# Layer 1 mixer: taps from clipped PSUM, mean square from layer 0's variance, last normalise on ScalarE, dt clipped ahead of softplus

### Which function is being tuned?

```python
xn = clip(norm_scale * (x * rsqrt(mean(x*x) + 1e-6)), -60000, 60000)
xc = causal_depthwise_conv(xn, conv_w, taps=4) + conv_b
xc = xc * sigmoid(xc)
dt_raw, v, gate_raw = split(xc @ in_proj_w, 3)
dt   = clip(softplus(dt_raw + dt_bias), 0.001, 2.0)
v_in = rope(v) * dt
L    = clip(cumsum_in_chunks_of_64(-dt), -20, 0); L_st = L - max(L)
chunk_out = exp(L_st) * cumsum(exp(-L_st) * v_in)      # then carries across chunks
out  = (head_mix(final) * sigmoid(gate_raw)) @ out_proj_w
x    = layernorm(x + out)                              # no weight, no bias
```

### Which lines change?

Seven edits. (1) The normalised rows are no longer copied from PSUM to SBUF (`xn_t`): VectorE clips them in PSUM against bounds divided by the norm's weight, the weight is folded into the taps, and ScalarE's first tap and VectorE's three others read PSUM; the bank is drained by the last tap. (2) The mean square is worked out once for all tiles from the variance of layer 0's last LayerNorm, which GpSimd copies into a spare column of `xres` in layer 0; the stage that took the statistics of every sequence is gone. (3) The last normalise goes from VectorE to ScalarE, behind the gates, with a shift that GpSimd works out. (4) dt is clipped ahead of softplus; the bias is added by ScalarE's Exp, now one a block; VectorE's clip behind it is gone. (5) The minimum with 20 is folded into the subtraction. (6) `rstd` has two buffers. (7) Eight small VectorE steps make the bounds once.

```diff
 # layer 0, GpSimd, step 4a
                 pool.wait_ge(var2_ready.sem, var2_ready.upto(s))
+                nc.gpsimd.tensor_copy(kept.rearrange("p (j r) -> p j r", r=ROW)[:, :, D], mv2[:, :, 1])
                 rsqrt(rstd2, var2, rstd2_ready)
 # mixer, GpSimd
-                pool.wait_ge(ms_ready.sem, ms_ready.upto(s))
-                nc.gpsimd.tensor_tensor(rstd, ms[:, 1], minus_half, ALU.pow).then_inc(rstd_ready.sem, 1)
+                if first(s, 0):
+                    pool.wait_ge(ms_made, 4)
+                nc.gpsimd.tensor_tensor(rstd[:, s.par], given, minus_half, ALU.pow).then_inc(rstd_ready.sem, 1)
...
-                nc.gpsimd.tensor_tensor(rstd1, var1, minus_half, ALU.pow).then_inc(rstd1_ready.sem, 1)
+                shift_chain.link(nc.gpsimd.tensor_tensor(rstd1, var1, minus_half, ALU.pow))
+                nc.gpsimd.tensor_tensor(shift1, minus_mean, rstd1, ALU.mult).then_inc(rstd1_ready.sem, 1)
 # mixer, ScalarE
-                    ps = front.read(act, s, f"xn{k}")
-                    front.drain(nc.scalar.activation(xn_t[:, k], ps[:], ACT.Identity, scale=norm_w[:, k:k + 1]), f"xn{k}")
-                for k in range(KD):
                     act.wait_ge(clip_ready.sem, clip_ready.upto(s, k + 1))
-                    nc.scalar.activation(acc[:, k], xn_t[:, k], ACT.Identity, bias=conv_b[:, k:k + 1],
+                    nc.scalar.activation(acc[:, k], front.tile(f"xn{k}")[:], ACT.Identity, bias=conv_b[:, k:k + 1],
...
-                nc.scalar.activation(dt[:, s.par], dt[:, s.par], ACT.Exp).then_inc(dt_exp.sem, 1)
+                    nc.scalar.activation(dt[:, s.par, k], dt[:, s.par, k], ACT.Exp, bias=dt_b[:, k:k + 1]).then_inc(dt_exp.sem, 1)
...
+        def output_stage(s):
+            def normed():
+                act.wait_ge(rstd1_ready.sem, rstd1_ready.upto(s))
+                act.wait_ge(x3_used.sem, x3_used.upto(s, -1))
+                for j in range(TILES):
+                    ins = nc.scalar.activation(x3[:, s.par, j, 0:D], u[:, j], ACT.Identity, bias=shift1[:, j:j + 1],
+                                               scale=rstd1[:, j:j + 1])
+                ins.then_inc(x3_ready.sem, 1)
+            return {"end": normed}
-        slots(act, [(2, scan_stage), (1, project_stage), (0, front_stage), (4, rout_stage)])
+        slots(act, [(2, scan_stage), (1, project_stage), (0, front_stage), (4, rout_stage), (3, output_stage)])
 # mixer, VectorE
-        def statistics_stage(s):
-            def norm():
-                moments(norm_chain, lambda j: token_rows(s, j)[:, 0], stats, mv)
-                norm_chain.link(nc.vector.tensor_tensor(ms[:, 0], mv[:, :, 0], mv[:, :, 0], ALU.mult))
-                nc.vector.scalar_tensor_tensor(out=ms[:, 1], ...)
+        def mean_squares():   # once, 4 small steps on 128x32
+        def bounds():         # once, 8 small steps
...
-                    front.taken(dve, s, f"xn{k}")
-                    nc.vector.tensor_scalar(xn_t[:, k], xn_t[:, k], RMS1_CLIP, -RMS1_CLIP, ALU.min, ALU.max
+                    ps = front.read(dve, s, f"xn{k}")
+                    nc.vector.tensor_scalar(ps[:], ps[:], clip_hi[:, k:k + 1], clip_lo[:, k:k + 1], ALU.min, ALU.max
                                             ).then_inc(clip_ready.sem, 1)
...
-                            out=a[:, back:], in0=xn_t[:, k, 0:SEQ - back], scalar=conv_w[:, k, TAPS - 1 - back:TAPS - back],
+                            out=a[:, back:], in0=ps[:, 0:SEQ - back], scalar=conv_w[:, k, TAPS - 1 - back:TAPS - back],
                             in1=a[:, back:], op0=ALU.mult, op1=ALU.add)
-                    ins.then_inc(conv_ready.sem, 1)
+                    front.drain(ins, f"xn{k}")
...
-                    proj.drain(nc.vector.tensor_scalar(dt[:, s.par, k], ps[:], dt_b[:, k:k + 1], 10.0, ALU.add, ALU.min), f"dt{k}")
+                    proj.drain(nc.vector.tensor_scalar(dt[:, s.par, k], ps[:], dt_lo[:, k:k + 1], dt_hi[:, k:k + 1], ALU.max, ALU.min),
+                               f"dt{k}")
...
-            def dt_out():
-                dve.wait_ge(dt_log.sem, dt_log.upto(s))
-                nc.vector.tensor_scalar(dt[:, s.par], dt[:, s.par], 0.001, 2.0, ALU.max, ALU.min).then_inc(dt_ready.sem, 1)
...
-                link(nc.vector.tensor_scalar(low, low, 20.0, None, ALU.min))
-                nc.vector.tensor_tensor(fall..., by_chunk, first_of_chunk, ALU.subtract)
-                link(nc.vector.tensor_tensor_scan(cc[:, 0], keep_s, by_chunk[:, :, CHUNK - 1], 0.0, ALU.mult, ALU.add))
+                nc.vector.scalar_tensor_tensor(out=fall..., in0=by_chunk, scalar=20.0, in1=first_of_chunk, op0=ALU.min, op1=ALU.subtract)
+                link(nc.vector.tensor_scalar(cc[:, 1], by_chunk[:, :, CHUNK - 1], 20.0, None, ALU.min))
+                link(nc.vector.tensor_tensor_scan(cc[:, 0], keep_s, cc[:, 1], 0.0, ALU.mult, ALU.add))
...
+                nc.vector.tensor_scalar(minus_mean, mv1[:, :, 0], -1.0, None, ALU.mult)
                 nc.vector.tensor_scalar(var1, mv1[:, :, 1], LN_EPS, None, ALU.add).then_inc(var1_ready.sem, 1)
...
-            def normed():
-                for j in range(TILES):
-                    ins = nc.vector.tensor_scalar(x3[:, s.par, j, 0:D], u[:, j], mv1[:, j, 0:1], rstd1[:, j:j + 1], ALU.subtract, ALU.mult)
-                ins.then_inc(x3_ready.sem, 1)
...
-        slots(dve, [(-1, statistics_stage), (3, output_stage), (2, scan_stage), (1, project_stage), (0, front_stage), (4, rout_stage)])
+        mean_squares()
+        slots(dve, [(3, output_stage), (2, scan_stage), (1, project_stage), (0, front_stage), (4, rout_stage)])
```

More of the change, by code:

```diff
@@ L63 @@
 RMS1_CLIP = 60000.0
+DT_LO, DT_HI = float(np.log(np.expm1(0.001))), float(np.log(np.expm1(2.0)))
 CONSTS = [("ident", P), ("upto", P), ("after", P), ("not_before", P), ("ones", P), ("hd_eye", L1_HD),
@@ L522, in norm @@
                 pool.wait_ge(var2_ready.sem, var2_ready.upto(s))
+                at = s.index * (TILES * ROW)
+                kept = xres[:, at:at + TILES * ROW] if isinstance(at, int) else xres[:, bass.ds(at, TILES * ROW)]
+                nc.gpsimd.tensor_copy(kept.rearrange("p (j r) -> p j r", r=ROW)[:, :, D], mv2[:, :, 1])
                 rsqrt(rstd2, var2, rstd2_ready)
@@ L1164, in layer1_mixer @@
     spare = cut.take(1)
[L1166 to L1169, removed]
+    ms = cut.take(NT)
+    inv = cut.take(NT)
+    rstd = cut.take(2, TILES)
+    clip_hi, clip_lo = cut.take(KD), cut.take(KD)
+    dt_hi, dt_lo = cut.take(KD), cut.take(KD)
     xr = cut.take(TILES, D)
-    xn_t = cut.take(KD, SEQ)
     acc = cut.take(KD, SEQ)
@@ L1193, in layer1_mixer @@
     rstd1 = cut.take(TILES)
+    minus_mean, shift1 = cut.take(TILES), cut.take(TILES)
     x3 = cut.take(2, TILES, ROW)
@@ L1226, in layer1_mixer @@
     ends_filled, ends_ready = sem("ends_filled"), sem("ends_ready")
-    ms_ready, rstd_ready, xr_ready = count("ms_ready", 1), count("rstd_ready", 1), count("xr_ready", 1)
+    ms_made, bounds_made = sem("mean_squares_made"), sem("bounds_made")
+    rstd_ready, xr_ready = count("rstd_ready", 1), count("xr_ready", 1)
     clip_ready, tap_ready = count("clipped", KD), count("first_tap_ready", KD)
-    conv_ready, xc_ready = count("conv_ready", KD), count("xc_ready", KD)
-    dt_exp, dt_log, dt_ready = count("dt_exp", 1), count("dt_log", 1), count("dt_ready", 1)
+    xc_ready = count("xc_ready", KD)
+    dt_exp, dt_ready = count("dt_exp", KD), count("dt_ready", 1)
     swap_ready, v_ready = count("v_swapped", 1), count("v_in_ready", 1, 1)
@@ L1318, in _ @@
         final_chain = Chain(pool, sem("pool_final_steps"), 1)
+        shift_chain = Chain(pool, sem("pool_shift_steps"), 1)
         def mix_weights():
@@ L1328, in norm @@
             def norm():
-                pool.wait_ge(ms_ready.sem, ms_ready.upto(s))
-                nc.gpsimd.tensor_tensor(rstd, ms[:, 1], minus_half, ALU.pow).then_inc(rstd_ready.sem, 1)
+                if first(s, 0):
+                    pool.wait_ge(ms_made, 4)
+                at = s.index * TILES
+                given = ms[:, at:at + TILES] if isinstance(at, int) else ms[:, bass.ds(at, TILES)]
+                nc.gpsimd.tensor_tensor(rstd[:, s.par], given, minus_half, ALU.pow).then_inc(rstd_ready.sem, 1)
             return {"norm": norm}
@@ L1372, in norm @@
             def norm():
+                shift_chain.begin(s)
                 pool.wait_ge(var1_ready.sem, var1_ready.upto(s))
-                nc.gpsimd.tensor_tensor(rstd1, var1, minus_half, ALU.pow).then_inc(rstd1_ready.sem, 1)
+                shift_chain.link(nc.gpsimd.tensor_tensor(rstd1, var1, minus_half, ALU.pow))
+                shift_chain.end()
+                nc.gpsimd.tensor_tensor(shift1, minus_mean, rstd1, ALU.mult).then_inc(rstd1_ready.sem, 1)
             return {"out": norm}
@@ L1399, in normed, with first_taps @@
                 for j in range(TILES):
-                    ins = nc.scalar.activation(xr[:, j], token_rows(s, j)[:, 0], ACT.Copy, scale=rstd[:, j:j + 1])
```

(82 more changed lines are left out.)

### Where does the old version spend its time?

One profiled execution on the slowest core, in us unless ns is written; L12 is line 12 of the kernel. 1 busy time (PEld: TensorE's weight loads), 2 busy tenths in 40 slices (PEclk: granted clock), 3 DMA queues, 4 the chain that ended last, 5 costly groups with the idle time before them and its releaser, 6 DMA issues. The chain is left out here.

```text
span 1284.1 us, 17614 instructions
## 1 busy us (share of the span) xinstructions
PE 1021.2 (80%) x5184; PEld 790.4 (62%) x5185; DVE 862.8 (67%) x1960; ACT 536.4 (42%) x751; POOL 515.3 (40%) x481
## 2 busy tenths in 40 slices
PE   3688888979898888986456676786654999999996
PEld 2566666757676766765322333443444889999996
DVE  3557586776768686866479999999842444455454
ACT  1544454453454544452255445453202344344441
POOL 1143426252443626263046656766741222222222
PEclk9888798988888898999578877877765999999998
DMA  6100000000000000000340000000015621111110
GB/s 222 22 1 14 1 14 1 10 5 4 9 0 14 1 14 0 13 1 1 103 165 0 1 0 17 16 17 8 20 39 166 225 94 38 32 41 32 39 32 5
DMA packets 31014, 46.17 MB, mean 36 GB/s; under 512 B 4654, under 2 KB 24751, under 8 KB 30705
## 3 DMA queue, kind: packets, MB, share of 16 engines
q1 hardware_dynamic: 21360, 31.47, 8.3%
q0 software_dynamic: 3408, 8.43, 1.8%
q10 hardware_dynamic: 6192, 5.68, 1.8%
HBM read 34.38 MB, written 11.05 MB: 35 GB/s over the span
## 5 line engine op out<-in xcount | busy, mean ns | idle before, releaser
L928 PE MATMUL l_bank<-l_split 128*128 128x512 f32 (+1 forms) x624 | 148.6, 382 | 9.7 <-DVE l_split L784 7.0
L2031 PE MATMUL moe_hidden<-l_buffers,xres 128*128 128x128 f32 x1248 | 149.5, 279 | 0.6 <-ACT xres L1962 0.6
L2031 PEld LDWEIGHTS moe_hidden<-l_buffers,xres 128*128 128x128 f32 x1248 | 146.3, 196 | 1.0 <-ACT xres L1962 1.0
L2040 PE MATMUL moe_out<-l_buffers 128*128 x624 | 141.0, 379 | 0.0
L928 PEld LDWEIGHTS l_bank<-l_split 128*128 128x128 f32 x624 | 110.3, 206 | 38.3 <-issue 15.4
L1730 PE MATMUL l_bank<-l_buffers 128*128 128x512 f32 x192 | 107.3, 711 | 31.6 <-ACT l_buffers L1439 16.6
L2040 PEld LDWEIGHTS moe_out<-l_buffers 128*128 128x128 f32 x624 | 115.6, 190 | 14.2
L737 DVE SCALAR_TENSOR_TENSOR l_buffers<-l_bank,l_buffers 128x511 f32<-128x511 f32 (+2 forms) x120 | 89.0, 748 | 34.7 <-ACT l_buffers L572 31.9
L1968 ACT ACTIVATE l_buffers<-l_buffers 128x1024 f32<-128x1024 f32 x39 | 41.2, 1057 | 160.4 <-DVE l_buffers L1986 160.4
L1932 POOL TENSOR_TENSOR l_buffers<-l_buffers 128x1 f32<-128x1 f32 x39 | 22.2, 568 | 186.7 <-DVE l_buffers L2002 186.7
L1730 PEld LDWEIGHTS l_bank<-l_buffers 128*128 128x128 f32 x192 | 42.6, 231 | 85.1 <-issue 56.1
(11 more groups left out here) (253 smaller groups left out, 2125.0 us busy)
## 6 DMA issues: line engine op xcount, KB each, us to landing
l_buffers<-in_w SPq DMA_DIRECT2D x16, 1024.0 KB, 5.8
l_buffers<-slots ACTq DMA_DIRECT2D x39, 129.0 KB, 2.1
xres<-in_x SPq DMA_DIRECT2D x1, 3584.0 KB, 17.7
l_buffers<-in_w_in SPq DMA_DIRECT2D x1, 1160.0 KB, 8.2
l_buffers<-in_tables SPq DMA_DIRECT2D x1, 1032.0 KB, 6.7
l_buffers<-l_buffers SPq DMA_DIRECT2D x8, 128.0 KB, 2.2
l_split<-l_own_hi SPq DMA_DIRECT2D x8, 128.0 KB
l_split<-l_own_lo SPq DMA_DIRECT2D x8, 128.0 KB
```

What stands on the lines that cost most here:

```text
L928: ins = mm(ps, a, b, start=(i == 0), stop=(i + 1 == len(pairs)))
L2031: ins = mm(hidden_t[s.par][:, f * P:(f + 1) * P], w1_now[:, s.par, k * FF + f * P:k * FF + (f + 1) * P], x_t[:, s.par, k], start=(k == 0), ...
L2040: ins = mm(outs[s.par][:, 0:D], h_t[:, s.par, f], weights[:, bass.ds(e * EXPERT_COLS + (KD * FF + f * D), D)], start=(f == 0), stop=(f == ...
```

### What were the times without the change?

| what | value |
| --- | --- |
| time, median of 3 | 1282.54 us |
| profiled execution: its own time, its span | 1285.88 us, 1284.1 us |
| mean granted TensorE clock | 0.871 |
| busy over the span: PE, DVE, ACT, POOL | 1021.2, 862.8, 536.4, 515.3 us |
| 740 to 800 us (mixer), of 60 us: PE, DVE, ACT, POOL | 42.21, 58.25, 28.83, 37.38 us; clock 0.79 |
| 800 to 860 us (mixer), of 60 us: PE, DVE, ACT, POOL | 46.69, 58.24, 27.55, 37.73 us; clock 0.76 |
| 960 to 1284 us (experts), of 324 us: PE, DVE, ACT, POOL | 291.73, 149.64, 125.31, 76.90 us; clock 0.94 |

### What was predicted before the run?

VectorE sets the mixer's pace at 35.1 us a turn; after the change rings of waits bind at 28 to 30 us. 1282.5 - 50 (turns) - 8 (ends) + 3 (layer 0's copy) gives about 1227 us, range 1200 to 1250.

### Faster or slower?

The kernel now needs 3.5% less time.

The changed kernel took 1240.94 us, the median of 4 executions (1237.74 to 1244.16), against 1284.68 us for the kernel before in the same comparison: a ratio of 0.9649, 95% interval 0.961 to 0.9687, so 43.7 us faster. The profiled execution took 1239.27 us with a span of 1237.5 us.

The account below looks back on a forecast made before the run.

Parts of the forecast that it names:

- the taps of the convolution: VectorE in the mixer: six taps at 1.70 us from SBUF fall to 0.75 us from PSUM, 5.7 us a turn.
- VectorE would be left with about 22 us a turn: Mixer: with 13.5 us of work gone from a 35.1 us turn, VectorE alone would need about 22 us.
- A ring of 28 to 30 us a turn: Mixer: waits among TensorE, ScalarE and GpSimd bind next, holding a turn at 28 to 30 us.
- That leg: Mixer, from head mix through ScalarE's routing copy and exponentials to GpSimd's growing product: 16 us, hardly shortening.
- 6 to 7 us on eight turns, some 50 us: Mixer: the saving per turn once waits bind, over eight turns, some 50 us in all.
- The statistics, normalise, clip and minimum: VectorE's mixer turn: statistics save 2.5 us, last normalise 4.1, dt's clip and folded minimum about 1.2.
- The two ends: Mixer: dropping the statistics turn ahead of the first sequence gives 3 to 5 us, fewer draining steps about as much.
- Layer 0's copy: GpSimd in layer 0, ahead of the reciprocal root VectorE waits for: under 1 us a sequence, costing 0 to 6 us.
- The experts: The experts' stage after the mixer: claimed untouched by the change.

Follow-up runs that it names:

- the second profile: The changed kernel with no edit, profiled and timed a second time: 1250.03 us, ratio 0.9737 to the kernel before.

### Why was the prediction right on the whole, and where it missed?

The forecast was 1227 us with a range of 1200 to 1250, and the kernel took 1240.9 us. The direction was right. The gain was put at 55.5 us and measured at 43.7 (34.3 when timed again). That the first median lies so near the forecast is in part luck: of the 46.6 us between the spans of the two profiled executions (1284.1 and 1237.5 us), 14.0 lie in layer 0, which the change hardly touches, and the mixer gave 35.8, or 39.2 in the second profile. Timed again, the kernel took 1250.03 us, the very edge of the range.

**The main cause.** The gain comes from the taps of the convolution, which VectorE now reads from PSUM. With this part of the change alone (the taps and the clip on PSUM, ScalarE's copy to SBUF gone), the kernel before went to 1244.6 us, a ratio of 0.9688 to before; with only this part undone, the changed kernel went back to 1280.9 us, 0.9969. The forecast had the term right in kind and a little small. It took 1.70 us a tap from SBUF and 0.75 us from PSUM, 5.7 us a turn, a turn being one step of the mixer's pipeline over the sequences. The 0.75 us came true, but in full turns, with all stages at work, the six taps had taken 11.4 us and now take 4.5, so 7 us went. With the taps alone changed, the full turn fell from 37.2 to 31.2 us, and in neither kernel did VectorE wait for another engine in it, so the end of ScalarE's copy is not needed to explain the gain. In the changed kernel with the taps back on SBUF VectorE waits 3.1 us a turn for that copy, and there the two are not told apart.

What the forecast did not say is why a tap was slow. From SBUF two taps took 1.53 us while GpSimd was idle, and six took 11.4 us while it worked; from PSUM six took 4.6 us beside the same GpSimd work, and GpSimd's two final products took 2.5 us instead of 3.3. By the Trainium skill, page "SBUF — State Buffer", section "Who interferes with whom", a VectorE instruction with two SBUF inputs contends with a GpSimd instruction that reads SBUF, and one with at most one SBUF input, outside the two-port modes, doesn't. The traces agree, with these numbers. The taps also lie on a ring, since the residual that lets TensorE begin the next head mix stands behind them on VectorE: with the taps from SBUF the head mix waited 9.3 us for it.

**VectorE would be left with about 22 us a turn: missed.** The prediction took 13.5 us off a turn. Busy time of a full turn went from 36.1 us of 37.2 to 29.4 us of 33.0, 6.7 us off, which the taps alone cover. Without the taps, VectorE had 24.7 us of work a turn before and 24.9 after. The statistics, the normalise and the two other steps left it, some 7 us, and about as much came back as waiting inside instructions that meet GpSimd. The folded minimum took 3.2 us where it takes 1.23 us beside an idle GpSimd; a minimum over 16 values a partition 2.3 us where it takes 0.17; and the new step that negates the mean, over 4 values, for which the prediction had no term, 2.0 to 2.3 us where it takes 0.17. The durations that were summed held waits for GpSimd, and taking those instructions off VectorE moved the collision, it did not remove it. With the last normalise put back on VectorE, that normalise took 5.5 us, the minimum was back at 1.23, and the kernel took 1248.0 us, between the changed kernel's two medians.

**A ring of 28 to 30 us a turn comes next: the kind was right, the ring was another, and it was too short.** The forecast had it run from the head mix through the routing copy to the exponentials and the growing product, 16 us, "hardly shortens". That leg went from 16.0 to 19.1 us. The link that ended last was GpSimd's reciprocal root of the mean square. It stands behind the previous turn's sum and product with dt, which now took 4.34 and 3.21 us for 2.35 us each, and ScalarE's normalise, table load and exponential must follow it, while GpSimd idles 4.36 us. Full turns were 33 us, and the mean of seven 30.9. So the term "6 to 7 us on eight turns, some 50 us" measured 28.9 us over the seven turns between the first decay scan and the last, and 32.5 in the second profile. With the root issued one turn ahead, full turns fell to 30.4 us and VectorE was nearly full again, 57.3 of 60 us. That the ring bound the turn is thus shown; that loosening it makes the whole kernel faster is not settled, as 1238.7 us can't be told from 1240.9.

**The statistics, normalise, clip and minimum count: missed.** They were given 7.8 of the 13.5 us. Beside the old taps they bring 4 us or so (1280.9 against 1284.9 us); beside the new ones nothing that shows in the time (1240.9 and 1250.0 us with them, 1244.6 without). In the traces they shorten the fill, from layer 0's end to the first decay scan, by 4 us, lengthen a full turn by some 2, and lengthen the drain behind the last scan by 4; seven turns together come to 216.6 and 213.0 us with them and 213.7 without.

**Fill, drain and layer 0.** The two ends were to bring about 8 us: the fill brought 7.9, the drain took 1.0. Layer 0's copy was given 0 to 6 us; added alone it left the time at 0.9989 (0.9959 to 1.0019), and each copy takes 0.19 us. Layer 0 was 14 us shorter in the changed kernel's first profile and 3 us in its second, one program both times, so some 11 us of the first profile's gain are not the change's; what sets them stays open. The experts gave back 2 to 3 us in the profiles.

### What carries over to other kernels?

Where VectorE and GpSimd work side by side, as here, an instruction's duration can hold a wait for the other engine as well as its own work; look in the timeline for pairs that end together before summing durations. Two things follow that are worth trying: give the instructions that read PSUM to the stretch in which GpSimd is busy, and those that read SBUF twice to a stretch in which it rests. And try the largest part of a many-part change alone: here it brought as much as the whole, and what the other parts took off VectorE came back to it as waits.

### What did the runs show of the hardware?

A small VectorE instruction on SBUF can cost over two microseconds. The minimum over 128x16 values took 0.17 us beside an idle GpSimd and 2.31 us when it began under a GpSimd product, and it ended within 0.03 us of that product. The negation over 128x4 values took 0.17 us beside an idle GpSimd and 2.26 us under another product. Both read one tensor from SBUF, so two SBUF inputs are not needed for a hold. The hold goes both ways: GpSimd's sum took 4.34 us for 2.35 when it began 0.09 us behind a VectorE scan of 2.29 us. The section "Who interferes with whom" of the Trainium skill's page "SBUF — State Buffer" calls this an exclusive lock that the first to issue holds for its whole instruction. The ends in the timeline of the changed kernel bear that out: the scan's at 772.5 us, the sum's at 774.7, the folded minimum's at 775.7, then the product's and the small minimum's together at 778.0.

Two profiles of one program differed by 10.7 us in layer 0 and by 3.4 us in the mixer, and medians of four executions of it, taken in different comparisons, by 9.1 us. Differences under 10 us between such kernels are better read stage by stage than from one median.
